# Second layer: other batches' projections inside the attention slots, one root and reciprocal for all heads; GRU operations in another order

**Profile.** One profiled execution on the slowest core, in us unless ns is written; L12 is line 12 of the kernel. 1 busy time (PEld: TensorE's weight loads), 2 busy tenths in 40 slices (PEclk: granted clock), 3 DMA queues, 4 the chain that ended last, 5 costly groups with the idle time before them and its releaser, 6 DMA issues. The chain is left out here.

```text
span 6231.1 us, 319969 instructions
## 1 busy us (share of the span) xinstructions
PE 5595.3 (90%) x135392; PEld 4421.1 (71%) x135392; DVE 3860.5 (62%) x18227; ACT 2571.6 (41%) x12703; POOL 2347.3 (38%) x7530
## 2 busy tenths in 40 slices
PE   4999999999999999999999976777777999999599
PEld 4999999999999999999999972222243555555244
DVE  5666666666666666666666645556436777777633
ACT  2444444444444444444444433344214555555311
POOL 3555555555555555555555530000003333333300
PEclk9999999999999999999999997888878999999799
DMA  3000000000000000000000000000012444443100
GB/s 117 5 5 5 5 5 5 5 5 5 5 5 5 5 5 5 5 5 5 5 5 5 5 4 21 12 10 21 21 41 61 82 85 79 85 79 68 61 14 13
DMA packets 329794, 153.70 MB, mean 25 GB/s; under 512 B 281136, under 2 KB 318000, under 8 KB 327216
## 3 DMA queue, kind: packets, MB, share of 16 engines
q1 hardware_dynamic: 328368, 133.41, 9.5%
HBM read 49.46 MB, written 4.19 MB: 9 GB/s over the span
## 5 line engine op out<-in xcount | busy, mean ns | idle before, releaser
L166 PE MATMUL osc<-tanh_parts,coupling_lo 128*128 128x4 f16 x32768 | 1190.3, 166 | 114.1 <-ACT tanh_parts L270 86.9
L188 PE MATMUL osc<-tanh_parts,coupling_hi 128*128 128x8 f16 x32768 | 1191.6, 168 | 32.7 <-issue 21.8
L270 ACT ACTIVATE tanh_parts<-q 128x8 f16<-128x8 f32 x3072 | 561.2, 209 | 1530.5 <-DVE q L440 1526.0
L166 PEld LDWEIGHTS osc<-tanh_parts,coupling_lo 128*128 128x128 f16 x32768 | 1043.9, 104 | 129.3 <-issue 96.1
L188 PEld LDWEIGHTS osc<-tanh_parts,coupling_hi 128*128 128x128 f16 x32768 | 1043.2, 104 | 75.4 <-issue 29.6
L202 PE MATMUL gates<-h_parts,w_hh_lo 128*128 128x4 f16 x24576 | 814.3, 166 | 41.5 <-DVE h_parts L367 31.9
L202 PE MATMUL gates<-h_parts,w_hh_hi 128*128 128x8 f16 x24576 | 812.3, 168 | 23.6 <-issue 22.8
L440 DVE TENSOR_REDUCE q<-osc 128x8 f32<-128x24 f32 x3072 | 518.1, 182 | 426.5 <-PE osc L188 418.5
L202 PEld LDWEIGHTS gates<-h_parts,w_hh_lo 128*128 128x128 f16 x24576 | 739.6, 104 | 48.3 <-DVE h_parts L367 35.3
L202 PEld LDWEIGHTS gates<-h_parts,w_hh_hi 128*128 128x128 f16 x24576 | 741.7, 104 | 30.4 <-issue 29.9
L418 DVE TENSOR_TENSOR tanh_parts<-tanh,tanh_parts 128x16 f16<-128x16 f32 x2048 | 452.9, 221 | 488.3 <-ACT tanh L272 396.2
(11 more groups left out here) (243 smaller groups left out, 10293.5 us busy)
## 6 DMA issues: line engine op xcount, KB each, us to landing
l_w_head<-in_qkv_w SPq DMA_DIRECT2D x48, 256.0 KB, 3.6
l_stage<-in_w SPq DMA_DIRECT2D x8, 1024.0 KB, 5.2
l_q_stack<-l_more_prob SPq DMA_DIRECT2D x192, 32.0 KB, 1.8
l_k_stack<-l_more_prob SPq DMA_DIRECT2D x192, 32.0 KB, 1.9
l_ada_w<-in_ada_w SPq DMA_DIRECT2D x1, 6144.0 KB, 17.3
x_time_major<-in_x SPq DMA_DIRECT2D x1, 4096.0 KB, 12.8
l_w_head<-in_out_w SPq DMA_DIRECT2D x16, 256.0 KB, 4.5
l_probT<-l_prob_parts SPq DMA_TRANSPOSE x256, 3.1
```

Source lines behind the costliest of these rows:

```text
L166: nc.tensor.matmul(OUT[h][:, 0, col:col + B], C[1][:, k, m * P:(m + 1) * P], TX[s % 2][:, k, 0:B], start=start, stop=False, skip_group_che ...
L188: r = nc.tensor.matmul(OUT[h][:, :, col:col + B], C[0][:, k, m * P:(m + 1) * P], TX[s % 2][:, k, :].rearrange("p (t b) -> p t b", t=2), st ...
L270: nc.scalar.activation(TX[s % 2][:, a:b, 0:B], kcols(q, a, b).rearrange("p (k b) -> p k b", b=B), ACT.Tanh, scale=1 / held).then_inc(c["hi ...
```

**Timings so far.**

| | before |
|---|---|
| median of 3 runs | 6248.91 us |
| profiled execution, its time / its span | 6232.91 / 6231.1 us |
| mean granted TensorE clock | 0.962 |
| busy share PE / DVE / ACT / POOL | 90 / 62 / 41 / 38% |
| recurrent loop | to about 3,735 us |
| layer 2, four batches | about 3,790 to 4,590 us |

**Task.**

```python
def _rms_norm(x, g):
    return x * rsqrt(mean(x * x, axis=-1) + 1e-6) * g
scale, shift = split(emb @ W_emb + b_emb, 2)
xn = _rms_norm(x, g_norm) * (1 + scale) + shift
q, k, v = heads(xn @ W_qkv)              # 4 batches, 16 heads of 32, 512 positions
q, k = _rms_norm(q, g_q), _rms_norm(k, g_k)
o = softmax(q @ k.T * 32 ** -0.5) @ v
return o + o @ W_out                     # x = x + layer2(x); layer 3 follows
```

**Patch.** Layer 2 becomes one sequence of 64 slots (batch, group of four heads, block of 128 keys). A slot holds four transposed-score matmuls, the four score matmuls of the head five slots ahead, and the value products of the slot before. Between them it does work of the next batch (projections, sums of squares, values, broadcasts), of the batch after that (norm of x) and of the previous batch (output projection). These share one PSUM bank, PX, handed on by the pair of semaphores `px_done` and `px_read` in a fixed order of uses. All heads' sums of squares gather in one 32-partition tile by selecting matmuls, take one root and one reciprocal, and are sent back by eight broadcasting matmuls. The first batch's projections and norms stand ahead of the slots, and the last batch's output behind them. ScalarE copies the attention output and the sums out of PSUM, and GpSimd takes over the squares and one residual addition. In the recurrent loop, GRU operations change places.

```diff
@@ act_step: s == 0
+                    if gru:
+                        gru_candidate(z)
                     nc.scalar.wait_ge(prev["clipped"], 1)
                 nc.scalar.activation(SQ[:, :], Q[s][z][:, :], ACT.Square, ...
                 if s == 0:
-                    if gru:
-                        gru_candidate(z)
@@ gru_update
         nc.vector.tensor_tensor(HX[:, :, 0:B], v(ON), v(ZH), ALU.add).then_inc(c["hhi_done"], 1)
+        yield
         nc.vector.tensor_tensor(H[z][:, :], ON[:, :], ZH[:, :], ALU.add).then_inc(c["h_ready"], 1)
@@ dve_step
             tanh_low(s)
+            if s == 0:
+                gru_part(update)
             cube(s)
...
+            elif s == 3:
+                gru_part(gates)
             add_up(s, 1)
         gru_part(gates)
         nc.vector.wait_ge(c["q_ready"], 8)
         nc.vector.tensor_scalar(Q[0][1 - z][:, :], RAW[:, :], ...
-        gru_part(gates)
@@ layer2
+    P_A, P_B = {0: 0, 1: 2, 2: 3, 3: 4, 4: 5, 5: 6}, {0: 1, 5: 7}
+    SSQ_AT = {1: (0, 1), 2: (2,), 3: (3,), 4: (4,), 5: (5,), 6: (6, 7)}
+    O_B, MS_B = {3: 0, 4: 1, 5: 2, 6: 3}, 6
+    V_A, V_B = {7: 0, 9: 2, 10: 3}, {7: 1}
+    BC_A, BC_B = {8: 0, 11: 4, 12: 5, 13: 6, 14: 7}, {8: 1, 9: 2, 10: 3}
@@ tensor
+        def claim(u):
+            wait(pe, px_read, u - 1 if u < FIRST else u)
+            return px_of(u)[:, :]
-            mm(PB[p % 2][:, :], ones_h[:, :], SQH[p % 2], start=True, stop=True).then_inc(nh, 1)
+            mm(SSQ, SEL[:, p, :], SQH[p % 2][:, :], start=(p == 0), stop=(p == NC - 1), ...
+        def broadcast(b, p):
+            out = claim(uses["bc", b, p])
+            pe.wait_ge(rh, b + 1)
+            mm(out, SELT[:, p, :], RH[:, :], start=True, stop=True).then_inc(px_done, 1)
+        for g in range(SLOTS):
+            b, s = divmod(g, HEADS)
+            more = b + 1 < B
+            ahead = g + 5 < SLOTS
+            scores_t(g, 0)
+            if ahead:
+                scores(g + 5, 0)
+            scores_t(g, 1)
+            if ahead:
+                scores(g + 5, 1)
+            if g:
+                values(g - 1)
+            scores_t(g, 2)
+            if ahead:
+                scores(g + 5, 2)
+            if more:
+                if s in P_A:
+                    project(b + 1, P_A[s])
+                if s in V_A:
+                    values_in(b + 1, V_A[s])
+                if s in BC_A:
+                    broadcast(b + 1, BC_A[s])
+            scores_t(g, 3)
+            if ahead:
+                scores(g + 5, 3)
+            if g + 4 < SLOTS:
+                max_rows(g + 4)
+            if more:
+                for p in SSQ_AT.get(s, ()):
+                    square_sums(b + 1, p)
+                if s in P_B:
+                    project(b + 1, P_B[s])
+            if b and s in O_B:
+                project_out(b - 1, O_B[s])
...
@@ scalar
-            nc.scalar.activation(SQH[p % 2], PA[p % 2][:, :], ACT.Square, scale=1 / WSCALE).then_inc(sqh, 1)
+            nc.scalar.mul(RAW[p], px_of(u)[:, :], 1 / WSCALE).then_inc(px_read, 1)
+            nc.scalar.activation(RH[:, :], SSQ, ACT.Sqrt, bias=eps[0:DH, :]).then_inc(hstd, 1)
+            nc.scalar.copy(RSUM, PS[:, :])
+            nc.scalar.copy(OU, PO[:, :]).then_inc(po_out, 1)
@@ vector
-            nc.vector.reciprocal(RH[p % 2], STDH[p % 2]).then_inc(rh, 1)
+                r = nc.vector.reciprocal(RH[:, i * w:(i + 1) * w], RH[:, i * w:(i + 1) * w])
```

More of the change, by code:

```diff
@@ L647, in layer2 @@
[L647 to L650, removed]
-    ORDER = (0, 4, 1, 5, 2, 6, 3, 7)
-    V_AT = {2: 0, 4: 1, 6: 2}
+    IDF = V[1][:, 0, 0:P]
+    room = weights.room[:, :, :, :].rearrange("p a k n -> p (a k) n")
+    PT = [room[:, 4 * i:4 * i + 4, :] for i in range(3)]
@@ new lines, in layer2 @@
+    OU, RSUM, OT = room[:, 12, :], room[:, 13, :], [room[:, 14 + i, :] for i in range(2)]
+    RAW = [room[:, 16 + p, :] for p in range(NC)]
+    PA, PB = ([bank(f"{n}{i}") for i in range(2)] for n in ("pa", "pb"))
+    PO, PS, PX, PM = bank("po"), bank("ps"), bank("px"), bank("pm")
+    SSQ, ROWS = PM[0:DH, :], PM[96:128, 0:T // 2].bitcast(F16)
+    w_hi, w_lo, consts, emb_mm, mod_done, mod_raw, pool_consts = (
+        sem(n) for n in ("w_hi", "w_lo", "consts", "emb_mm", "mod_done", "mod_raw", "pool_consts"))
@@ new lines, in layer2 @@
+    use("ms", 0)
+    for p in range(NC):
+        use("p", 0, p)
+    for tc in range(K):
+        use("v", 0, tc)
+    use("ms", 1)
+    for p in range(NC):
+        use("bc", 0, p)
+    FIRST = len(uses)
+    for b in range(B):
+        for s in range(HEADS):
+            for kind, at in (("p", P_A), ("v", V_A), ("bc", BC_A), ("p", P_B)):
+                if s in at:
+                    use(kind, b + 1, at[s])
+            if s in O_B and b:
+                use("o", b - 1, O_B[s])
+            for kind, at in (("v", V_B), ("bc", BC_B)):
+                if s in at:
+                    use(kind, b + 1, at[s])
+            if s == MS_B:
+                use("ms", b + 2)
@@ L654, in layer2, with px_of @@
+    for m in range(K):
+        use("o", B - 1, m)
+    def px_of(u):
+        return PO if u < FIRST and u % 2 else PX
     mm, stt, tt, ts = (nc.tensor.matmul, nc.vector.scalar_tensor_tensor, nc.vector.tensor_tensor,
@@ L683, in _ @@
     def _(pool):
-        nc.gpsimd.memset(IDF, 0.0).then_inc(ident_done, 1)
-        pool.wait_ge(ident_done, 1)
-        nc.gpsimd.affine_select(out=IDF, in_=IDF, compare_op=ALU.not_equal, fill=1.0, base=0,
[L687 to L698, removed]
+        nc.gpsimd.memset(SEL[:, :, :], 1.0 / DH).then_inc(pool_consts, 1)
@@ new lines, in square_h, with low_h, low_o @@
+        def square_h(b, p):
+            n = b * NC + p
+            pool.wait_ge(px_read, uses["p", b, p] + 1)
+            wait(pool, ssq, n - 1)
+            wait(pool, qlo, b * NC)
+            nc.gpsimd.tensor_tensor(SQH[p % 2][:, :], RAW[p], RAW[p], ALU.mult).then_inc(sqh, 1)
+        def low_h(b, p):
+            pool.wait_ge(qhi, b * NC + p + 1)
+            nc.gpsimd.tensor_tensor(QL[p % 4][:, :], QN[p % 2][:, :], QH[p % 4][:, :], ALU.subtract).then_inc(qlo, 1)
+        def low_o(g):
+            b, c = divmod(g, K)
+            pool.wait_ge(ot, g + 1)
+            nc.gpsimd.tensor_tensor(XV[:, c, b, :], XV[:, c, b, :], OT[g % 2], ALU.add).then_inc(xo, 1)
+            pool.wait_ge(ohi, g + 1)
+            nc.gpsimd.tensor_tensor(OP[1][:, c, :], OT[g % 2], OP[0][:, c, :], ALU.subtract).then_inc(olo, 1)
@@ new lines, in _ @@
+        for p in range(NC):
+            square_h(0, p)
+        for p in range(NC):
+            low_h(0, p)
+        for g in range(SLOTS):
+            b, s = divmod(g, HEADS)
+            if b + 1 < B and s in P_A:
+                square_h(b + 1, P_A[s])
+            if g % 4 == 3 and g > 4:
+                low_o(g // 4 - 1)
+            if b + 1 < B:
+                if s in BC_A:
+                    low_h(b + 1, BC_A[s])
+                for at in (P_B,):
+                    if s in at:
+                        square_h(b + 1, at[s])
+                if s in BC_B:
+                    low_h(b + 1, BC_B[s])
@@ L721, in project @@
[L721 to L724, removed]
+            c = ORDER[p]
+            out = claim(uses["p", b, p])
+            if p == 0:
+                pe.wait_ge(xhi, (b + 1) * K)
             last = len(PARTS) * K - 1
             for i, (a, x, k) in enumerate((a, x, k) for a, x in PARTS for k in range(K)):
-                r = mm(PA[p % 2][:, :], WQ[a][:, k, c * P:(c + 1) * P], XN[x][:, k, :], start=(i == 0),
-                       stop=(i == last))
@@ L729, in project @@
-            r.then_inc(proj, 1)
-        def head_norm(b, p):
-            n = b * 2 * K + p
-            pe.wait_ge(sqh, n + 1)
[L734 to L737, removed]
-            mm(PB[p % 2][:, :], ones_h[:, :], SQH[p % 2], start=True, stop=True).then_inc(nh, 1)
+                if p == 0 and (x, k) == (1, 0):
+                    pe.wait_ge(xlo, (b + 1) * K)
+                if b == 0 and p == 0 and (a, k) == (1, 0):
+                    pe.wait_ge(w_lo, K)
@@ new lines, in project, with square_sums @@
+                r = mm(out, WQ[a][:, k, c * P:(c + 1) * P], XN[x][:, k, :], start=(i == 0), stop=(i == last))
+            r.then_inc(px_done, 1)
+        def square_sums(b, p):
+            n = b * NC + p
+            pe.wait_ge(sqh, n + 1)
+            if p == 0:
+                wait(pe, hstd, b)
+            mm(SSQ, SEL[:, p, :], SQH[p % 2][:, :], start=(p == 0), stop=(p == NC - 1),
+               skip_group_check=True).then_inc(ssq, 1)
+        def broadcast(b, p):
+            out = claim(uses["bc", b, p])
+            pe.wait_ge(rh, b + 1)
+            mm(out, SELT[:, p, :], RH[:, :], start=True, stop=True).then_inc(px_done, 1)
@@ L749, in values_in, with project_out @@
-            r.then_inc(v_mm, 1)
-        def scores(b, h, i):
-            n = (b * HEADS + h) * K + i
+                r = mm(out, XN[x][:, k, tc * P:(tc + 1) * P], WQ[a][:, k, 2 * D:3 * D], start=(i == 0),
```

(247 more changed lines are left out.)

360 lines of the change are left out of this document (109 added, 251 removed).

**Forecast.** TensorE was to become layer 2's limit: 427 us for 48 slots, 88 for the last 16, 85 for the first batch and 20 for the last output make 620 instead of 800, so 6,070 us, between 6,000 and 6,140.

**Effect.** Run time went down by 3.4%.

The changed kernel takes 6025.14 us (median of 4 runs, 6019.49 to 6039.55) against 6246.11 us before: the ratio is 0.9662, 95% interval 0.9646 to 0.9679, some 211 us less.

What follows compares the result with a forecast made beforehand.

Steps and rivals of the forecast that it cites:

- 180 us from layer 2: Second layer: other batches' work put inside 64 attention slots and 28 of 32 head reciprocals removed, 620 us instead of 800.
- 85 were put: Start of layer 2: the first batch's projections and norms stay in the open and take 85 us.
- 427 + 88 = 515: Layer 2's 64 slots: 48 with another batch's work take 427 us, the last 16 take 88 us.
- 8.9 were put: Time in us of each of 48 layer 2 slots that also hold another batch's work.
- 20 were put: End of layer 2: the last output takes 20 us.
- a slot's own work as 6 us at the old clock: Attention slot: busy times of transposed scores, scores, values and sums over 64 give about 6 us.
- estimate of 4.8: Attention slot's own work at full clock, with 0.26 us for a matmul: 4.8 us.
- 4.8 + 3.9: Slot's own work at full clock, 4.8 us, plus another batch's matmuls, norms and broadcasts, some 3.9 us per slot.
- 5.5 for the last 16 slots: Layer 2's last 16 slots take 5.5 us each, 88 us in all.
- TensorE becomes the limit: Layer 2: neither stage was at TensorE's limit before; its arithmetic stays while waits are filled, so TensorE becomes the limit.
- 0 to 5 us of loss over 112 steps: Recurrent loop: one more vector operation before the last state sum may delay tanh's low part by 0.05; gates release earlier.
- The rival: Layer 2's single shared bank makes slots wait for readers: 13 us for 48 slots, layer 817, kernel 6,270 us; slower, chance 0.02.

**Why the prediction was right.**

**The main cause.** Layer 2 went from 854.5 to 645.5 us because TensorE's waits were filled with other work or taken away: its idle time fell from 240.4 to 80.3 us, and its mean granted clock rose from 0.83 to 0.91. The largest part that a run shows by itself is the spreading of the next batch's work over the slots: with the same operations in one lump per batch the kernel's ratio was 0.984 instead of 0.9662, and layer 2 took 746.3 us with 142.3 us of idle time, so the spreading is worth 100.8 us of the 209, and 62 of the 160 us of idle time. The remaining 108 us came with the rest, which the lumped kernel shares: one root and reciprocal for all heads, output projections and the norms of x inside the slots, scores computed five heads ahead instead of one, and copies out of PSUM. These parts were not run singly. The traces name waits that went with them: of the value products for the normalized output (38.9 us before, 1.0 in the changed and in the lumped kernel), of the output projection for the low part of its input (24.7 us before, 2.3 in the changed kernel), and of the first projection for the low part of the output weights (20.2 us before; now it waits 10.5 us for the norm of x instead).

**The forecast.** It put 6,070 us, with 180 us from layer 2; the kernel takes 6,025. The direction, the place and the kind of gain (TensorE's waits in both stages, filled from other batches, at a higher clock) were right. The sizes, counted from 55 us behind the end of the loop as the forecast did: it summed 620 us, and 590 came. The first batch took 71 us to its first transposed scores where 85 were put. The 64 slots took 495 us instead of 427 + 88 = 515: 8.4 us each with another batch's work where 8.9 were put (403.8 us between the value products of slots 0 and 48). The last output took 24 us where 20 were put.

Two steps of that sum are weaker than its result. It took a slot's own work as 6 us at the old clock from rows of 110.0 us for transposed scores and 84.5 us for value products. The second row has only 384 of the 512 value products; the other 128, and as many sums, stand in rows of their own:

```profile
L789 PE MATMUL l_po<-l_more_prob,l_v 128*32 128x512 f32 x128 | 43.7, 726 | 0.0
L792 PE MATMUL l_ps<-l_more_prob,l_ones_s 128*32 128x512 f32 x128 | 41.1, 691 | 0.0
```

With them the same sum gives (110.0 + 108.2 + 128.2 + 122.5) / 64 = 7.3 us, which in turn is too much, since it adds up groups that overlap on the engine. In the changed kernel, slots late in the last batch with scores but no other batch's work took 4.2 to 5.0 us, so the forecast's estimate of 4.8 came out right by luck: what it left out and what it counted twice about cancelled. Then it put 8.9 for the sum 4.8 + 3.9, and 5.5 for the last 16 slots, without saying where the extra comes from. Those slots averaged 4.9 us, but they are of three kinds: 6.7 us with an output projection inside, 4.2 to 5.0 without, and 3.4 to 4.4 for the last ones, which have no scores left to compute.

**What was missing in it.** It said TensorE becomes the limit. That holds for slots 1 to 7 (58.9 of 59.4 us busy). In slots 8 to 15 TensorE is busy 61.8 of 70.2 us and VectorE 51.1, and one more head reciprocal's worth of work beside each scaling costs nearly its full time: 84 us for 24, and of the 30.6 us that the first batch paid, 18.0 were TensorE's waits and 12.6 slower matmuls. In slots 0 to 7, behind the maxima, the same number cost 23.

The forecast named the 28 removed reciprocals but gave them no price of their own. Run with the batches one after another and the reciprocals replaced by copies, they gave 48 us (6195.35 to 6147.21), since the first scores then waited 61.2 us for the stacking DMA. In the new order of slots, the same amount of VectorE work put back beside each scaling took 94 us: the kernel then saved 117 us instead of 212 on the same chip (6195.35 to 6078.22, and to 5983.82). With the work at that place, the two parts are worth more together than their sum, 48 + 117 = 165 us. At another place they may not be: the same work in the early slots cost only 23 us.

The Trainium skill's page "VectorE: DVE Perf Modes", section "First, the fixed hardware budget", says that a reciprocal runs as an iterative divide with a repeat count of 8. The traces agree in kind: 3.35 us for 128 x 512 values, against 0.48 us for a copy of the same size.

**The recurrent loop.** The forecast was 0 to 5 us of loss over 112 steps, from a delayed low part of tanh and an earlier release of the gates. The new order alone gave a ratio of 0.9998 (0.9989 to 1.0007): between 7 us of gain and 4 us of loss for the whole kernel. That agrees with the forecast, but it can't tell a loss of 0 to 5 us from nothing. The wait that the forecast started from, TensorE idle from 2006.08 to 2006.27, is not in the trace of the kernel before: the products ahead of that point fill the engine until 2006.25.

```profile
2005.67 0.58 PE L166 MATMUL osc<-tanh_parts,coupling_lo 128*128 128x4 f16 x16
```

The 15.7 us by which the loop was longer in one profiled pair would have misled: with the same order, two kernels' loops ended 20 us apart on one chip.

**The single bank.** The rival said that 48 slots would take 13 us each, with the shared bank waiting for its readers. They took 8.4 us. A distance of 13.4 us between two slots' value products does occur, where two projections and an output product fall between them, but there TensorE works: in the stretch that holds it, it is busy for 69.7 of 73.3 us. TensorE's waits for the scalings that give the bank back came to 6.0 us in the whole of layer 2, with attention to do between two uses; in the lump it cost 0.84 us at each broadcast but the first.

**The clock.** At granted clock 1.00 the half-precision matmuls of 512 columns start every 0.22 us, at 0.50 every 0.40 to 0.43 us. The Trainium skill's page "TensorE: Matmul & The Clock Gate", section "Wait — 56ns, not 53.3ns?", gives 215.7 and 426.7 ns for the two levels; the trace agrees. With the reciprocals' work back in the late slots, their clock fell from 0.93 to 0.78 and TensorE's busy time for the same matmuls rose from 61.8 to 74.4 us: here waits were paid a second time, in slower matmuls behind them.

**What to carry to other kernels.**

Before you move work into another stage, look at the very slots where it lands, at the free time of every engine there and at what stands directly behind the work: 24 pieces of some 3.6 us cost 23 us where VectorE was busy half of the time, and 84 us where it was busy some 70% and the work stood ahead of the instruction that frees a shared bank. Which of the two counts for more was not tried. Taking away a slow operation in a serial chain gave only what was left until the next hidden wait, here half of it; look for the transfer or engine that was just in time before you sum. And judge small changes of a long loop from repeated runs, not from one pair of traces.

**What the runs showed of the hardware that was not expected.**

The length of the recurrent loop varies with nothing of it changed: in two kernels with the same loop code, on one chip, it ended at 3,685.3 and 3,705.3 us. What makes the difference was not tried. Two chips also ran the kernel before at 6195 and 6242 us, so only ratios on one chip are compared.
